# Twelve start-up fillers in place of fourteen, and none between the two halves of the query-key projection

### Which function is being tuned?

```python
x = LN(x + self_attention(x))        # qkv = x @ w_qkv.T + b; 16 heads of 16, rope on q and k, causal softmax
x = LN(x + gat(ctx, adj=x))          # two 8-head graph attention layers, the mask made from x
x = LN(x + moe(x))                   # top 4 of 16 gated experts of 176, and a shared one of 704
```

### Which lines change?

The number of start-up fillers goes from 14 to 12, and the two fillers between half 0 and half 1 of the projection go. Nothing else differs.

```diff
-WARM_START, WARM_LOAD, WARM_UNIT, WARM_DIVIDE = 14, 2, 1, 1
+WARM_START, WARM_UNIT, WARM_DIVIDE = 12, 1, 1
...
                         pe.matmul(PS[:, t, :], ones2[:], row2[:, 0:QK], start=False, stop=True,
                                   skip_group_check=True).then_inc(S["proj_ps"], 1)
-                if k == 0:
-                    keep_warm(WARM_LOAD, 7)
```

### What does the profiler show before the change?

The page is one execution under the profiler, slowest core; times in us unless marked ns, Lnnn a source line. Parts: engine busy times, 40 slices in busy tenths (PEclk is TensorE's granted clock), DMA queues, the critical chain, the costliest instruction groups (busy, mean ns, idle before and its releaser), DMA issues.

```text
span 110.3 us, 2136 instructions; the slowest of 8 cores (108.7 to 110.3 us)
## 1 busy us (share of the span) xinstructions
PE 102.0 (92%) x811; PEld 73.9 (67%) x811; DVE 72.0 (65%) x196; ACT 61.7 (56%) x149; POOL 11.1 (10%) x26
## 2 busy tenths in 40 slices
PE   6999999979979999898999899999999999999940
PEld 2343677668656566566674664767999999999820
DVE  3202956885536889986878875589997595842231
ACT  3412135477756999993779740497677465026110
POOL 7000000038812020000000001200000000000000
PEclk9999999999999999999999999999999999999997
DMA  2989849989999999970000000000000000000001
GB/s 62 191 227 268 209 91 392 253 253 309 318 324 352 346 387 318 354 281 0 6 0 0 0 6 0 0 0 0 0 3 0 6 0 0 0 0 0 0 0 48
DMA packets 4143, 13.79 MB, mean 125 GB/s; under 512 B 869, under 2 KB 2405, under 8 KB 4006
## 3 DMA queue, kind: packets, MB, share of 16 engines
q1 hardware_dynamic: 3846, 13.14, 38.7%
q10 hardware_dynamic: 288, 0.52, 2.1%
HBM read 13.53 MB, written 0.13 MB: 124 GB/s over the span
## 4 chain that ended last, share of the span: by engine, by line
PE 69%; DVE 14%; ACT 11%; issue 2%; POOL 1%; DVEq 0%; ACTq 0%
PE PS L946 13%; PE PS L962 11%; PE PS L535 7%; ACT work L385 5%; PE PS L544 3%; PE PS L628 3%; PE PS L619 3%; PE PS L582 3%; PE PS L694 3%; PE PS L955 3%; ACT work L376 3%; PE PS L684 2%; PE PS L666 2%; PE PS L611 2%; PE PS L564 2%
## 5 line engine op out<-in xcount | busy, mean ns | idle before, releaser
L946 PE MATMUL PS<-w,spare 128*128 128x352 f32 x96 | 18.3, 337 | 0.2 <-DVE w L1031 0.2
L946 PEld LDWEIGHTS PS<-w,spare 128*128 128x128 f32 x96 | 15.7, 188 | 0.9 <-issue 0.4
L535 PE MATMUL PS<-const-bfloat16-1.0 128*128 128x512 bf16 x45 | 14.7, 455 | 0.8 <-PEq L1375 0.8
L962 PE MATMUL PS<-probs,work 128*128 128x256 f32 (+1 forms) x56 | 13.3, 381 | 0.0
L385 ACT ACTIVATE work<-work,gmin 128x256 f32<-128x256 f32 x24 | 12.0, 511 | 0.2
L376 ACT ACTIVATE work<-PS,self 128x256 f32<-128x256 f32 x24 | 9.2, 489 | 3.4 <-PE PS L602 3.4
L962 PEld LDWEIGHTS PS<-probs,work 128*128 128x128 f32 (+1 forms) x56 | 10.2, 190 | 1.4 <-issue 0.3
L1267 DVE SCALAR_TENSOR_TENSOR slots<-gy,comb,PS 128x176 f32<-128x176 f32 x20 | 7.1, 395 | 5.8 <-PE PS L946 5.8
L1080 DVE CUSTOM_DVE_ANT_0 work<-work,mk 128x256 f32<-128x256 f32 x24 | 9.0, 421 | 1.4 <-ACT work L376 1.4
L535 PEld LDWEIGHTS PS<-const-bfloat16-1.0 128*128 128x128 bf16 x45 | 4.9, 114 | 6.6 <-issue 4.7
L1015 DVE TENSOR_REDUCE slots<-PS 128x4 f32<-128x1024 f32 (+1 forms) x6 | 7.2, 1223 | 2.9 <-PE PS L619 2.9
(11 more groups left out here) (191 smaller groups left out, 174.7 us busy)
## 6 DMA issues: line engine op xcount, KB each, us to landing
probs<-in_wdown SPq DMA_DIRECT2D x1, 3584.0 KB, 15.9
wg_sb<-in_wgate SPq DMA_DIRECT2D x2, 1760.0 KB, 14.6
wu_sb<-in_wup SPq DMA_DIRECT2D x2, 1760.0 KB, 20.3
wqkv_sb<-in_wqkv ACTq DMA_DIRECT2D x2, 256.0 KB, 4.1
gw<-in_gatw SPq DMA_DIRECT2D x1, 371.0 KB, 7.6
xT_sb<-in_xT SPq DMA_DIRECT2D x2, 128.0 KB, 4.4
wqkv_sb<-in_wqkv SPq DMA_DIRECT2D x1, 256.0 KB, 6.7
wo_sb<-in_wo SPq DMA_DIRECT2D x4, 64.0 KB, 5.5
```

What stands on the lines that cost most here:

```text
L535: pe.matmul(PS[:, bank, 0:cols], warm[:, 0:P], warm[:, 0:cols], start=True, stop=True, skip_group_check=True)
L946: mm = pe.matmul(PS[:, bank + c % 2, 0:CH], a, b, start=(n == 0), stop=(n == len(terms) - 1))
L962: mm = pe.matmul(PS[:, 4, 0:D], hidT[0:n, i, :], wd_sb[0:n, i, :], start=False, stop=(i == NHT - 1), skip_group_check=True)
```

### What were the times without the change?

| what | value |
|---|---|
| median time (3 runs, 111.70 to 111.96) | 111.82 us |
| profiled execution: its own time, its span | 111.99 us, 110.3 us (core 1) |
| spans of the eight cores | 108.7 to 110.3 us |
| TensorE busy, share of the span | 102.0 us, 92% |
| VectorE, ScalarE busy | 72.0 us, 61.7 us |
| chain that ended last: TensorE, VectorE, ScalarE | 69%, 14%, 11% |
| granted TensorE clock from 0 to 24 us, core 1 | 1.00 |
| `x0` on core 1: issued, landed after | 0.8 us, 3.2 us |
| two weight halves, issued from 0.8 us: median to landing | 4.1 us on core 1, 5.5 us on core 6 |
| first weight load of half 0 on core 6: starts, waited for `xT_sb` | 6.27 us, 0.59 us |
| value weights on core 1: issued, landed after | 2.57 us, 6.7 us |

### Did it help?

The edit saved 0.59% of the run time.

| | before | changed |
|---|---|---|
| median | 111.87 us (5 runs, 111.70 to 112.08) | 111.35 us (5 runs, 110.83 to 123.83) |
| ratio, with its 95% interval | | 0.9941 (0.9921 to 0.9961) |
| profiled execution: its time, its span | 111.99 us, 110.3 us | 111.35 us, 109.6 us |
| spans of the cores in it | 108.7 to 110.3 us | 107.7 to 109.6 us |

The ratio stands for 0.66 us (0.0059 x 111.87), the medians for 0.52 us.

The account below looks back on a forecast made before the run. TensorE was taken to bound the start, its chain running through all 16 fillers; two start fillers give 0.43 us and the two between the halves 0.43 us: 111.82 - 0.86 = 110.96 us. Forecast 110.95 us, range 110.5 to 111.6 us.

Parts of the forecast that it names:

- The clock at the start: TensorE's start-up: 512 columns pass at 1.2 GHz before about 6.9 us, then at 2.4 GHz, though the granted clock reads 1.00.
- A filler at half pace gives only half its time: Fillers ahead of the clock's rise: real work takes their slow place, so all four give 0.86 us, not 1.29 us.
- The data are there: Start of the projection: x0 landed near 4.0 us, value weights near 9.3 us, wanted at 10.9 us.
- the term of the start fillers: Ahead of the projection: taking out the first two fillers gives 0.43 us.
- The term of the fillers between the halves: Between the projection's halves: taking out the two later fillers, 0.215 us each, gives 0.43 us.
- The gain lasts to the end: From the values on: core 3 starts them at 10.27 us against core 1's 11.7 us and ends 1.6 us sooner.
- The rise put off by a gap: Rival, late-data core: a gap after twelve fillers delays the clock's rise, costing 2 us: 112.9 us; chance of slower 0.09.

### Why was the prediction right in direction and range, and 0.2 to 0.4 us too low?

**Main cause.** The kernel is faster because four fillers left the path on which TensorE starts the projection, and every core's end follows that start one to one. The two fillers between the halves carry most: taken out alone they gave 0.45 us (ratio 0.9960, 0.9946 to 0.9975). The two at the start, taken out alone, gave 0.19 us (0.9983, 0.9967 to 1.0000). The sum, 0.64 us, agrees with the whole change's 0.66 us (0.9941, 0.9921 to 0.9961; 0.44 to 0.88 us). The forecast was a gain of 0.86 us, at the upper end of that interval.

**The clock at the start: held.** The prediction took the fillers ahead of 6.9 us as running at half pace, though the granted clock reads 1.00. Ahead of their core's rise fillers take 0.43 us each, behind it 0.215 us, in both kernels. The Trainium skill, in "TensorE: Matmul & The Clock Gate", section "The HAM clock gate", says that the gate watches windows that run freely and don't start with the kernel, so that the rise comes at a moment that differs, by ±500 ns. The trace agrees that it differs, and shows more than that: in one execution the fourteen fillers took 4.58 us on one core, where seven were slow, and 6.03 us on another, where thirteen were, so the rise moved by some 3 us.

**A filler at half pace gives only half its time: held as a mechanism.** The plain sum of the rows, 1.29 us, was cut to 0.86 us since real work takes the fillers' place at the slow pace. In a kernel with the change but with zeros multiplied in place of data, so that the projection waits for no transfer, the time was 111.01 us beside 111.88 us: 0.87 us by the medians, 0.73 us by the ratio (0.48 to 0.98 us), which holds 0.86 us and not 1.29 us. In its profile all twelve fillers of the slowest core were slow, and it started the values 0.81 us ahead of the slowest core of before. With only the two start fillers gone, the slowest core of the profile waited for nothing and started them 0.36 us ahead, where two slow fillers last 0.86 us.

**"The data are there": this step failed.** The prediction took the data to be there when TensorE wants them. It rested on one core, where `x` had landed at 4.0 us, and it put another core's landing near 6.2 us into its rival alone. But the metric takes the worst of eight cores, in each run anew. In the changed kernel's profile (111.35 us) the weights of core 1 landed at 6.39 us; it stood still for 1.53 us and was the slowest, though its clock had risen early. On such a core the start fillers cost nothing, as they fill a wait, and their removal gives nothing. So the term of the start fillers was mis-sized: 0.43 us forecast, 0.19 us measured (0 to 0.37 us). The term of the fillers between the halves was forecast at 0.43 us and measured at 0.45 us.

That late data take the rest of the forecast is shown in that one execution and argued for the others. In a second profile of the same kernel the slowest core waited 0.65 us for the second half of `x`, but that execution took 111.02 us and lacked nothing of the forecast. Without executions over 112 us the changed kernel's median is 111.20 us, and that of the kernel that multiplies zeros 111.00 us; their ratios to the kernel before, 0.9940 and 0.9935, do not settle it.

**The gain lasts to the end: held.** Span less the start of the values was 98.3 to 98.6 us on all sixteen cores of the profiles before and after, and, with four start fillers, 98.4 us on a core that started them as late as 14.4 us. On the two cores that the prediction compared, the starts lie 1.45 us apart and the spans 1.6 us.

**The rise put off by a gap: real, but not what twelve fillers showed in a profile.** The prediction's rival was that a gap ahead of the rise puts the rise off. With four start fillers TensorE stood still from 2.7 us until its data came, 1.5 to 4.2 us later, and on the slowest core the product then ran at 1.2 GHz until about 12 us: 114.48 us, in one run. With eight, in an execution of 110.94 us, a gap of 0.31 us did not put the rise past about 6.7 us. Six of the ten runs with eight had a core 2 to 4 us behind most others, and the median was 112.62 us; no trace of such a run was taken, so its cause stays open. In the profiles of the changed kernel every core had risen by 6.9 us.

### What carries over to other kernels?

A filler ahead of the clock's rise costs only what its columns take at the fast pace (0.215 us of its 0.43 us here), and nothing on a core that would wait for data anyway; one behind the rise, between two pieces of real work, costs its full time. On several cores that share no work, read the start on each core and in more than one profile: the slowest one changes its reason (clock or data) as well as its number. Take start fillers away with care: with four, gaps of 1.5 to 4.2 us ahead of the rise put it off, and the run took 2.6 us longer than the kernel before.

### What did the runs show of the hardware that was not expected?

- The granted clock of the profile does not show the slow start: it reads 1.00 from 0 to 24 us before the change, while 512 bf16 columns take 0.43 us ahead of the rise; the pace has to be read from the distance of the weight loads (0.43 us against 0.215 us). With four fillers it read 1.00 too, in a product at half pace until about 12 us on the slowest core.
- The landing of the same first transfers scatters widely from core to core: the first half of `x`, issued at 0.8 us, took 3.1 to 5.4 us in one execution of the changed kernel.
- Once up, the clock held over a gap of 1.53 us: core 1 of the changed kernel ran its product at full pace behind it.
- In 12 further runs of the changed kernel two had one core with a mean granted clock of 0.976 to 0.978 and a span of 110.7 and 111.3 us, and a third a core of 110.6 us at 0.989; the three took 112.34 to 113.03 us, more than any of the 47 runs of the kernel before made beside the experiments (111.31 to 112.27 us), none of which had a core under 0.988. The kernel that waits for no data had two such cores in 12 runs (0.977 and 0.979), so a wait for data isn't needed for it. The 19 runs with only one of the two pairs of fillers gone had none. The cause was left open.
